# Packing two convolution scales of a linear attention, and moving weights, guards and collection of the second experts into one block

### Which function is being tuned?

```python
# attention: 16 heads, each 8 query, 8 key and 8 value channels
qkv = _conv(x, qkv_w, qkv_b)
s3 = _conv(_conv(qkv, dw3_w, dw3_b, groups=C3, pad=1), pw3_w, pw3_b, groups=HEADS)
s5 = _conv(_conv(qkv, dw5_w, dw5_b, groups=C3, pad=2), pw5_w, pw5_b, groups=HEADS)
multi = jnp.concatenate([qkv, s3, s5], axis=1)
q, k = relu(q), relu(k)                       # per head and scale
v = jnp.concatenate([v, jnp.ones_like(v[:, :, :1])], axis=2)
vk = jnp.einsum('bhdn,bhen->bhde', v, k)
out = jnp.einsum('bhde,bhen->bhdn', vk, q)
out = out[:, :, :-1] / (out[:, :, -1:] + EPS)
...
# limited experts: E = 8, each takes at most C = 1280 tokens of 8192
hmid = jax.nn.relu(jnp.einsum('ecd,edf->ecf', buf, w1) + b1[:, None, :])
ybuf = jnp.einsum('ecf,efd->ecd', hmid, w2) + b2[:, None, :]
y_tok = ybuf[idx, pos_g] * (prb * kept)[:, None]
y = jnp.nan_to_num(y_tok.reshape(B, L, D), nan=0.0, posinf=10000.0, neginf=-10000.0)
...
x = x + _from_tokens(y, x)
```

### What was edited?

The 3x3 scale computes only key and value, 16 outputs, twice in one matmul: the second 16 outputs use taps shifted by one column, and the moving operand takes every second column, so that one unit of three tap rows covers the whole image (even columns in the lower 16 outputs, odd ones in the upper). The 3x3 scale's query, with its 3x3 taps padded to 5x5, takes the eight outputs of the 5x5 scale that were free. A group has three units in place of four, the second scale is transposed in 4 units in place of 8, and its queries are read from the third scale's tile. In the limited experts the token's weight travels as one more column of its row, VectorE multiplies and guards each part before it is scattered, and the results are collected, transposed, added and stored at the end of the same block; `combine` is no longer called for them. `x` of the second image has a load and a semaphore of its own.

```diff
+K_OUT, FREE_OCTET = (2, 2, 0, 0), (1, 0, 3, 2)
+UNITS = 3 * HG
+TR_FIRST, TR_UNITS = (0, 2 * HG, 3 * HG), 5 * HG
...
-                for s, n in enumerate((3, 5)):
-                    dve.tensor_tensor(taps[s][:, :, :, :],
-                                      pw[:, s, :, None, :].broadcast_to([K, HEADS, n, SLOT]),
-                                      dw[:, s, :, 0:n, None].broadcast_to([K, HEADS, n, SLOT]), ALU.mult).then_inc(taps_made, 1)
+                for w in range(2):
+                    octet = slice(2 * DIM * w, 2 * DIM * (w + 1))
+                    dve.tensor_tensor(tap3[:, :, :, octet], pw[:, 0, :, None, octet].broadcast_to([K, HEADS, 3, 2 * DIM]),
+                                      dw3[:, w, :, :, None].broadcast_to([K, HEADS, 3, 2 * DIM]), ALU.mult).then_inc(taps_made, 1)
+                for o in range(4):
+                    octet = slice(DIM * o, DIM * (o + 1))
+                    dve.tensor_tensor(tap5[:, :, :, octet], pw[:, 1, :, None, octet].broadcast_to([K, HEADS, 5, DIM]),
+                                      dw5[:, o, :, :, None].broadcast_to([K, HEADS, 5, DIM]), ALU.mult).then_inc(taps_made, 1)
...
                     conv(i, odd, 0)
-                    conv(i, odd, 1)
                     if not first:
                         router.take(dve, i - 1, 0, gram_ps)
                     divide(i, 0, 0, last)
                     if not first:
                         router.take(dve, i - 1, 1, gram_ps)
                     divide(i, 0, 1, last)
+                    conv(i, odd, 1)
                     conv(i, odd, 2)
+                    if not first:
+                        router.take(dve, i - 1, 2, gram_ps)
                     conv(i, odd, 3)
                     if not first:
-                        router.take(dve, i - 1, 2, gram_ps)
+                        router.choose1(dve, i - 1)
                     conv(i, odd, 4)
-                    if not first:
-                        router.choose1(dve, i - 1)
-                    conv(i, odd, 5)
                     if not first:
                         router.choose2(dve, i - 1)
                         router.choose3(dve, i - 1)
-                    conv(i, odd, 6)
-                    conv(i, odd, 7)
+                    conv(i, odd, 5)
...
                 def to_sbuf(i, s, hg):
-                    g = 4 * s + hg
                     gram_done.wait(act, i, s)
-                    for k in range(2):
-                        tr_done.wait(act, i, 2 * g + k + 1)
-                        to = tok[:, 4 * k:4 * k + 4, :, 0:P].rearrange("p t o (h g e) -> p t o h g e", g=HG, e=DIM)[:, :, :, :, hg]
-                        of = tr[k][:, :].rearrange("p (t o h e) -> p t o h e", t=4, o=4, h=4)[:, :, K_OCTET[hg]:K_OCTET[hg] + 2]
+                    for k in range(1 if s == 1 else 2):
+                        n = tr_at(s, hg, k)
+                        tr_done.wait(act, i, n + 1)
+                        if s == 1:
+                            to = tok[:, :, :, 0:P].rearrange("p t o (h g e) -> p t o h g e", g=HG, e=DIM)[:, :, :, :, FREE_OCTET[hg]]
+                            of = tr[n % 2][:, :].rearrange("p (t o h e) -> p t o h e", t=8, o=2, h=4)
+                        else:
+                            to = tok[:, 4 * k:4 * k + 4, :, 0:P].rearrange("p t o (h g e) -> p t o h g e", g=HG, e=DIM)[:, :, :, :, hg]
+                            at = (K_OUT if s else K_OCTET)[hg]
+                            of = tr[n % 2][:, :].rearrange("p (t o h e) -> p t o h e", t=4, o=4, h=4)[:, :, at:at + 2]
                         act.activation(to, of, ACT.Identity).then_inc(tok_ready.sem, 1)
...
                 def conv(i, hg, scales=(1, 2)):
                     rep_in[hg].wait(pe, i, REP_BYTES)
-                    for s in scales:
-                        n = (3, 5)[s - 1]
-                        for j in range(2):
-                            u = conv_at(s, hg, j)
-
-
-                            if u < 2:
-                                pad_ready.wait(pe, i, 7 + u)
-                                (out_ready, den_ready)[u].wait(pe, i, 0)
-                            else:
-                                relu_ready.wait(pe, i, u - 1)
-                            for dy in range(n):
-                                row = 16 * j + dy + (5 - n) // 2
-                                for h in range(4):
-
-                                    src = rep[:, (HG * i + hg) % REPS, h, row * PITCH:(row + 16) * PITCH].rearrange("p (y x) -> p y x", x=PITCH)
-                                    last = pe.matmul(rows16(cv[j][SLOT * h:SLOT * (h + 1), :]), taps[s - 1][:, 4 * hg + h, dy, :],
-                                                     src[:, :, 0:W], start=(dy == 0), stop=(dy == n - 1))
-                            last.then_inc(conv_done.sem, 1)
+                    for k in ((0,) if scales == (1,) else (1, 2) if scales == (2,) else (0, 1, 2)):
+                        u = 3 * hg + k
+                        n, j = (3, 0) if k == 0 else (5, k - 1)
+
+
+                        if u < 2:
+                            pad_ready.wait(pe, i, 7 + u)
+                            (out_ready, den_ready)[u].wait(pe, i, 0)
+                        else:
+                            relu_ready.wait(pe, i, u - 1)
+                        n_rows, step = (H, 2) if k == 0 else (H // 2, 1)
+                        for dy in range(n):
+                            row = 16 * j + dy + (5 - n) // 2
+                            for h in range(4):
+
+                                src = rep[:, (HG * i + hg) % REPS, h, row * PITCH:(row + n_rows) * PITCH].rearrange("p (y x) -> p y x", x=PITCH)
+                                last = pe.matmul(cv[u % 2][SLOT * h:SLOT * (h + 1), :].rearrange("p (y x) -> p y x", y=n_rows), (tap5 if k else tap3)[:, 4 * hg + h, dy, :],
+                                                 src[:, :, 0:W:step], start=(dy == 0), stop=(dy == n - 1))
+                        last.then_inc(conv_done.sem, 1)
 
                 def to_tokens(i, s, hg, slot, last_turn):
-                    g = 4 * s + hg
                     if hg == 0:
 
                         if s == 0:
@@ -796,14 +815,15 @@
                             xn_ready.wait(pe, i + 1, 2)
                         elif s == 1:
                             out_ready.wait(pe, i, 2)
-                    for k in range(2):
+                    for k in range(1 if s == 1 else 2):
+                        n = tr_at(s, hg, k)
                         if s == 0:
                             relu0_ready.wait(pe, i, hg + 1)
                         else:
-                            relu_ready.wait(pe, i, conv_at(s, hg, k) + 1)
-                        tok_ready.wait(pe, i, 2 * g + k - 1)
+                            relu_ready.wait(pe, i, 3 * hg + (1 if s == 1 else k + 2))
+                        tok_ready.wait(pe, i, n - 1)
                         for t in range(4):
-                            last = pe.matmul(tr[k][:, t * P:(t + 1) * P].rearrange("p (o h e) -> p o h e", o=4, h=4), att[:, slot, hg, (4 * k + t) * P:(4 * k + t + 1) * P],
+                            last = pe.matmul(tr[n % 2][:, t * P:(t + 1) * P].rearrange("p (o h e) -> p o h e", o=4, h=4), att[:, slot, hg, (4 * k + t) * P:(4 * k + t + 1) * P],
                                              ident[:, :].rearrange("p (h o e) -> p o h e", o=4, e=DIM), start=True, stop=True, is_transpose=True)
                         last.then_inc(tr_done.sem, 1)
...
                 def apply(i, s, j, slot, last_turn):
+
                     n = 2 * s + j
+                    if s == 1:
+                        relu_ready.wait(pe, i, UNITS)
                     w2_ready.wait(pe, i, 2 * (s + 1))
                     if s == 1 and not last_turn:
                         (xn_ready if j == 0 else pad_ready).wait(pe, i + 1, 1 if j == 0 else 8)
-                    elif s == 1 and j == 1:
-                        relu_ready.wait(pe, i, 16)
...
                     for w2, ps in zip((w2n, w2d), nd_banks[s][j]):
                         for hg in range(HG):
-                            last = pe.matmul(ps[SLOT * hg:SLOT * (hg + 1), :], w2[:, hg].rearrange("p h d -> p (h d)"),
+                            last = pe.matmul(ps[SLOT * hg:SLOT * (hg + 1), :], w2[:, FREE_OCTET[hg] if s == 1 else hg].rearrange("p h d -> p (h d)"),
                                              att[:, slot, hg, j * HALF:(j + 1) * HALF], start=True, stop=True)
                     last.then_inc(nd_done.sem, 1)
 
@@ -893,15 +914,15 @@
                     gram(i, 1)
                     to_tokens(i, 2, 0, s2, last)
                     to_tokens(i, 2, 1, s2, last)
-                    apply(i, 1, 0, s1, last)
-                    apply(i, 1, 1, s1, last)
+                    apply(i, 1, 0, s2, last)
+                    apply(i, 1, 1, s2, last)
...
-                        link(dve.tensor_tensor(weights[:, t, 0], weights[:, t, 0], kept[:, t], ALU.mult))
```

(150 more changed lines are left out.)

73 lines of the change are left out of this document (40 added, 33 removed).

### What did one profiled run look like?

One profiled execution on the slowest core, in us unless ns is written; L12 is line 12 of the kernel. 1 busy time (PEld: TensorE's weight loads), 2 busy tenths in 40 slices (PEclk: granted clock), 3 DMA queues, 4 the chain that ended last, 5 costly groups with the idle time before them and its releaser, 6 DMA issues. The chain is left out here.

```text
span 2096.8 us, 45622 instructions
## 1 busy us (share of the span) xinstructions
PE 1668.7 (80%) x16932; PEld 908.6 (43%) x16933; DVE 1073.2 (51%) x2168; ACT 730.4 (35%) x1705; POOL 451.1 (22%) x459
## 2 busy tenths in 40 slices
PE   4699999999999999971999993674789995169943
PEld 2134343434343434331566662541655554147731
DVE  3227565565646555643344335613989846511128
ACT  2022222313132313111333334431778757423323
POOL 1000202011111102022355552300000003725432
PEclk8899999999999999995999995796899996589975
DMA  8716262626253444441222225305011100123213
GB/s 281 193 31 173 61 159 62 164 57 157 68 126 93 114 107 107 115 141 32 62 71 75 71 58 160 99 2 104 4 44 24 43 23 30 36 78 93 68 54 135
DMA packets 116366, 187.45 MB, mean 89 GB/s; under 512 B 21881, under 2 KB 87437, under 8 KB 113123
## 3 DMA queue, kind: packets, MB, share of 16 engines
q1 hardware_dynamic: 98680, 138.94, 26.2%
q0 software_dynamic: 15696, 43.50, 6.3%
q10 hardware_dynamic: 1818, 2.58, 0.4%
HBM read 74.74 MB, written 55.93 MB: 62 GB/s over the span
## 5 line engine op out<-in xcount | busy, mean ns | idle before, releaser
L785 PE MATMUL attention_ps_a<-moe_big,attention_tap 120*32 120x512 f32 x4096 | 450.3, 595 | 5.1 <-DMA moe_big<-attention_pad 5.1
L785 PEld LDWEIGHTS attention_ps_a<-moe_big,attention_tap 120*32 120x32 f32 x4096 | 139.8, 109 | 305.3 <-issue 296.5
L331 POOL DMA_INDIRECT rows<-attention_r_xt,attention_r_slot x128 | 124.7, 974 | 441.8 <-DVE attention_r_slot L288 266.8
L514 DVE TENSOR_SCALAR attention_att<-attention_ps_a,attention_consts 128x512 f32<-128x512 f32 x128 | 103.5, 809 | 206.3 <-PE attention_ps_a L785 203.3
L537 DVE RECIPROCAL attention_rs<-attention_sq 128x512 f32<-128x512 f32 x48 | 160.7, 3348 | 42.6 <-ACT attention_sq L685 41.8
L1471 POOL DMA_INDIRECT results<-gated_y,gated_dest x144 | 139.9, 971 | 154.0 <-ACT gated_y L1412 100.4
L2049 PE MATMUL sample_ps_s<-sample_spread,sample_dist 64*32 64x64 f32 (+1 forms) x6144 | 123.3, 250 | 40.3 <-DVE sample_spread L1956 22.1
L2000 ACT ACTIVATE sample_spread<-sample_dist,sample_own 128x1024 f32<-128x1024 f32 x128 | 140.3, 1154 | 41.7 <-DVE sample_dist L1944 41.6
L1349 PE MATMUL gated_ps_x<-moe_big,gated_xT 128*128 x296 | 142.4, 605 | 9.2 <-issue 5.7
L2049 PEld LDWEIGHTS sample_ps_s<-sample_spread,sample_dist 64*32 64x32 f32 (+1 forms) x6144 | 107.3, 111 | 87.6 <-issue 87.0
L1440 DVE TENSOR_TENSOR gated_hid<-gated_gate,gated_ps_x 128x256 f32<-128x256 f32 x148 | 59.2, 419 | 153.4 <-ACT gated_gate L1407 147.5
(11 more groups left out here) (259 smaller groups left out, 2605.2 us busy)
## 6 DMA issues: line engine op xcount, KB each, us to landing
moe_big<-attention_pad SPq DMA_DIRECT2D x630, 114.8 KB
rows<-in_zeros POOLq DMA_DIRECT2D x12, 1225.5 KB, 11.8
gated_xin<-rows SPq DMA_DIRECT2D x38, 258.0 KB, 2.9
k_yin<-results SPq DMA_DIRECT2D x16, 512.0 KB, 4.7
sample_image<-xrows SPq DMA_DIRECT2D x32, 256.0 KB, 4.6
moe_big<-in_moe_w SPq DMA_DIRECT2D x3, 2048.0 KB
limited_xin_e<-rows SPq DMA_DIRECT2D x9, 645.0 KB, 4.6
X<-in_x SPq DMA_DIRECT2D x8, 512.0 KB, 6.6
```

The costliest lines, as they stand in the source:

```text
L331: pool.indirect_dma_start(self.rows, bass.IndirectOffsetOnAxis(ap=self.slot[:, b % 2, j, t:t + 1], axis=0), self.xt[:, (b + (j if b == B - ...
L514: dve.tensor_scalar(att[:, slot_of(odd, s), hg, j * HALF:(j + 1) * HALF], cv[j][:, :], bias[:, s, hg:hg + 1], floor[:, hg:hg + 1], ALU.add ...
L785: last = pe.matmul(rows16(cv[j][SLOT * h:SLOT * (h + 1), :]), taps[s - 1][:, 4 * hg + h, dy, :], src[:, :, 0:W], start=(dy == 0), stop=(dy ...
```

### How fast was the old version?

| item | value |
|---|---|
| profiled execution | 2098.69 us, span 2096.8 us, granted TensorE clock 0.898 |
| TensorE busy | 1668.7 us (80%) |
| VectorE busy | 1073.2 us (51%) |
| ScalarE busy | 730.4 us (35%) |
| GpSimd busy | 451.1 us (22%) |
| guards in `combine`, mean of one over 128x512 | L1559 858 ns, L1560 520 ns, L1562 692 ns, L1566 728 ns |

### What did the forecast say?

The prediction took TensorE to bound the attention. From 2097.7 us it took 80 us for the attention and a net 34 us for the end, giving 1984 us, range 1962 to 2010.

### Did it help?

New time over old: 0.9425, so faster.

The changed kernel takes 1977.5 us, the median of 4 runs (1972.89 to 1980.82), where the kernel before takes 2097.89 us on the same chip. The ratio is 0.9425, with a 95% interval of 0.94 to 0.9449: 120 us less. The profiled execution is one of the longer two, 1980.77 us with a span of 1978.7 us, 118.1 us under the span before.

A forecast was written before the change was run, and what follows sets the result against it.

The forecast's parts named there:

- Who bounds the attention: In the attention: TensorE bounds the kernel, 96 of the 100 us from 500 to 600 busy at full granted clock.
- The convolution: In the attention: steps of 0.88 us fall from 512 to 416, for -84 us.
- way to slower: 3x3 scale reading every second column: steps three times as long add 168 us, about 2152 us; slower given 0.02.
- The second scale's tokens: In the attention: 32 fewer transposing units of 0.54 us, ScalarE's wider copies giving back some 4 us: -13 us.
- 17 us held back: In the attention: gain given back for VectorE's unchanged order behind shorter convolutions and first-image row copies coming no faster.
- The guards inside the experts: In the limited experts: about 4 us of guards a part fits on VectorE, costing perhaps 3 us in late loads.
- Behind the last part: At the end: guards 7 us, scatter 5, first loads 3, sixteen groups, last store; about 37 us less.

### Why was the prediction right, with terms that missed both ways?

The forecast of 1984 us, with 1962 to 2010 as its range, holds against 1977.5 us. The main cause of the measured outcome is the smaller number of convolution steps (one step is one tap row of one unit, for four heads) in an attention that is bound by TensorE: its convolution matmuls fell from 450.3 to 378.4 us of busy time and the token transposes from 104.6 to 87.5 us, and a later turn, which handles one image, from 110 to 99 us at full granted clock in both. On one chip the kernel before took 2099.43 us, 2080.02 us with only the second image's load split off, and 1989.79 us with the whole change to the attention: the packing alone is worth 90.2 us and the load 19.4 us. The whole change took 1977.5 us beside 2097.89 us. The forecast came near this number with terms that were off both ways, and that they offset one another was luck.

- **Who bounds the attention.** Said to be TensorE, and it is: a later turn lost 11.0 us, and TensorE's busy time in it 11.1 us (105.02 to 93.90).
- **The convolution, forecast at -84 us.** Measured -71.9 us. The number of steps (512 to 416) was right; this term was mis-sized, since it took the new steps to cost what the old ones do. A step that reads every second column takes 1.01 us in the unit that stands alone, where the old steps take 0.885. With 16 rows of adjacent columns read in place of 32 rows of every second one, which computes half of the 3x3 keys and values at wrong places, the convolution's busy time was 367.6 us instead of 378.4 and the kernel took 1967.57 us. The forecast had named such dearer steps as its way to slower, and priced them at three times the time; they cost an eighth more (0.11 us on 0.88). The Trainium skill's page "SBUF — State Buffer" says, in the note on cachelines of its section "Door 1: The DMA port swizzle", that two hits in each 16-byte line keep full bandwidth. Every second fp32 column makes two such hits inside a row, yet the same 24 matmuls took 3.08 us against 2.79 us with adjacent columns. This does not show that the sentence is wrong: a row of the slot copies is 34 fp32, eight and a half such lines, so that in every second row the first and the last read hit a line once, and the rows also became half as long. No run shows which of these costs the 11 us.
- **The second scale's tokens, forecast at -13 us.** Measured -17.1 us in busy time. The forecast let ScalarE's wider copies give back 4 us of it; they gave back about 1 us. The transposes waited 17.2 us for them before and 15.9 us after, and the key-value products waited 8.7 us in all before and 11.1 us after.
- **17 us held back.** The forecast gave back this much of the gain, because VectorE's work between the evictions would hide behind shorter convolutions and the first image's slot copies would come no faster. This step failed. No wait for an eviction is in the new trace in front of the convolution, the wait for slot copies is 5.1 us in both, and a later turn lost the full 11 us.
- **The load of the second image, not in the sum at all.** This step was left out. The second image's centering had waited 19.6 us for loads of all seven images behind the slot copies, and the clock fell to 0.50 meanwhile. With only this load split off in the kernel before, it took 2080.02 us, 19 us less. This, with the 17 us held back for nothing, is why the attention gave 109 us instead of 80: 71.9 and 17.1 us of busy time and 21.8 us (the first turn of the kernel before with the load split off, 86.2 against 108.0 us) add to 110.8, and the 1 us of the wider copies goes off.
- **The guards inside the experts, forecast to cost 3 us.** Measured 14.1 us, from 172.3 to 186.4 us between the first load of rows and the last output matmul; this term was mis-sized. VectorE had the room on average (67 of 129 us busy), but a guard waits for the scatter of the tile it writes, up to 3.4 us, and the copy of the next transposed rows stands behind it in VectorE's program: TensorE was idle for 10.5 us in front of such copies. With three tiles for the results in place of two that was 4.3 us, and the stage took 179.5 us.
- **Behind the last part, forecast at 37 us less.** Measured 29.6 us. Guards and scatter took 19 us from TensorE's last matmul to the first load, instead of 12: the scatters of the last three parts follow one another, and GpSimd waits 2.2 us for one part to land before it starts the next. The sixteen groups took 18.5 us where the forecast had 18, but by another path, which is luck: the forecast paced them by transposes at half clock, 1.13 us a group, and what ended last were the loads, under a DMA share of 0.93, while the transposes were busy for only 12.2 us. The last store took 8 us.

The limited experts and the end behind them missed by 11 and 7 us to the bad and the attention by 29 us to the good; the stretches that the change does not touch took 3.7 us more and the start 2.7 us more. These nearly cancel (118.1 us of the span were saved where 114 were forecast), and that luck is why the sum missed the median by only 6.5 us.

### What carries over to other kernels?

Where one engine is 95% busy, as TensorE was here, removed busy time can be booked nearly in full, but look through its waits too: a single long one, here a load with one semaphore for seven images, can be worth a sixth of the gain. Work moved to an engine with idle time costs what stands behind it in that engine's order; count the waits that come with it, and not only its busy time. Price an instruction with a new access pattern from a row of that pattern, or give it a margin.

### What did the runs show of the hardware?

- An fp32 matmul on 120 rows and 32 columns whose moving operand is 32 rows of 16 elements, every second one, cost more than one with 16 rows of 32 adjacent elements: 24 matmul instructions, four side by side, took 3.08 us against 2.79 us at full granted clock, and the whole convolution 378.4 us against 367.6 us, though only 96 of its 416 steps read so: 10.8 us over 96 steps, 0.11 us each. Whether the stride or the shorter rows cost this is not shown.
- TensorE's idle stretch of 20 us was followed by a granted clock of 0.50 in the window from 100 to 110 us and 0.94 in the next; with the load split off both were at 1.00.
- GpSimd's scatters of 128 rows each start 1.3 to 1.5 us apart within a part, and 2.2 us passed at the end from the last one of a part to the first of the next, while GpSimd waited for the landing; earlier in the stage this wait was up to 4.9 us.
